# Two chained layer norms computed as one, and two further rewrites at stage seams, in a six-stage Perceiver kernel

### Which function is being tuned?

```python
x = x + L0_xattn(_layernorm(x), ctx, ctx, ...)   # out = ln(attention @ Wo + bo + Qp) * ln_gamma + ln_beta
x = x + L0_attn(_layernorm(x), ...)              # inside: xn = (x - mu) * rsqrt(var + 1e-5) * gamma
x = x + L0_ffn(_layernorm(x), ...)               # inside: normed = ln(x) * w + b; returns normed input + experts
x = x + L1_xattn(_layernorm(x), ctx, ...)        # inside: xn = ln(x) * g_x + b_x
x = x + L1_attn(_layernorm(x), ...)
x = x + L1_ffn(_layernorm(x), ...)
# cross attention: attn = softmax(scores); out = attn @ V   (denominators = sums of exp over the keys)
# L0_ffn returns hidden_states + moe_out, with hidden_states the outer norm of x
```

### Which lines change?

It does three things. (1) Where two norms stand in a row, the second's statistics are no longer taken: the normed copy has mean zero and variance v / (v + eps), so one scale, the root of v * (1 + eps) + eps * eps, does for both. Where the outer norm itself must be kept (in front of the first feed-forward), its own root and scale are made apart, by `keep_first`. (2) The first cross attention's output norm subtracts the mean and multiplies by gamma in one instruction that waits for the mean alone, and multiplies by the root and adds to x in a second. (3) The denominators of the last batch in the first cross attention are spread by a matmul with a matrix of ones and zeros, `placing`, into PSUM, where the reciprocal reads them; the eight DMAs of that batch are gone. The transposes of the next norm stand one loop step earlier.

```diff
-    def moments(self, dve, t, k=0):
+    def moments(self, dve, t):
...
+        if self.inner:
+            pool.tensor_scalar(rstd[:, at], aggr[:, t, 1:2], 1.0 + EPS, EPS * EPS, ALU.mult, ALU.add).then_inc(self.eps_added, 1)
+        else:
+            pool.tensor_scalar(rstd[:, at], aggr[:, t, 1:2], EPS, None, ALU.add).then_inc(self.eps_added, 1)
+        pool.wait_ge(self.eps_added, t + 1)
+        pool.tensor_tensor(rstd[:, at], rstd[:, at], self.core.minus_half[:, 0:1], ALU.pow).then_inc(self.rooted, 1)
+        if self.keep:
+            kept = self.core.next_kept
+            pool.tensor_scalar(kept[:, at], aggr[:, t, 1:2], EPS, None, ALU.add).then_inc(self.kept_added, 1)
+            pool.wait_ge(self.kept_added, t + 1)
+            pool.tensor_tensor(kept[:, at], kept[:, at], self.core.minus_half[:, 0:1], ALU.pow).then_inc(self.kept_rooted, 1)
...
-        if self.keep and k == 0:
-            dve.wait_ge(self.normed[0], t + 1)
-            dve.tensor_tensor(x, x, y, ALU.add).then_inc(self.kept_x, 1)
...
+    def keep_first(self, dve, t):
+
+        _, aggr, _ = self.core.next_work
+        x, kept = self.core.x[:, t, :], self.core.next_kept
+        dve.wait_ge(self.kept_rooted, t + 1)
+        dve.tensor_scalar(self.core.first_normed[:, :], x, aggr[:, t, 0:1], kept[:, t:t + 1], ALU.subtract, ALU.mult).then_inc(self.first, 1)
+        dve.wait_ge(self.first, t + 1)
+        dve.tensor_tensor(x, x, self.core.first_normed[:, :], ALU.add).then_inc(self.kept_x, 1)
...
@@ first cross attention, DMA queue @@
-                move_denominators(B - 1)
@@ first cross attention, TensorE @@
+                def place_denominators(guards):
+
+                    misc_free(guards)
+                    pe.wait_ge(out_taken, B)
+                    pe.wait_ge(setup.sem, setup.at("placing"))
+                    pe.matmul(psM, placing[:, :], o[:, B - 1, :], start=True, stop=True).then_inc(misc.done("d"), 1)
...
-                    for t in at_out(i, 7):
+                    for t in at_out(i, 6):
                         turn_next(t, done)
...
+                place_denominators(G2)
                 project_out(TT - 1, G2)
@@ first cross attention, VectorE @@
                 def out_norm(t):
+                    dve.wait_ge(ln.sem, ln.at("aggr", t))
+                    dve.scalar_tensor_tensor(mixed[:, t, :], mixed[:, t, :], aggr[:, t, 0:1], gam[:, :], ALU.subtract, ALU.mult)\
+                       .then_inc(ln.done("scaled"), 1)
...
+                    dve.scalar_tensor_tensor(core.x[:, t, :], mixed[:, t, :], rstd[:, t:t + 1], core.x[:, t, :], ALU.mult, ALU.add)\
+                       .then_inc(ln.done("x"), 1)
...
                 take_out(B - 1)
-                normalise(B - 1)
+                dve.wait_ge(misc.sem, misc.at("d"))
+                dve.reciprocal(od[:, B - 1, :], psM).then_inc(misc_taken.done("d"), 1)
+                multiply(B - 1, misc_taken.sem, misc_taken.at("d"))
@@ first self-attention, VectorE, each step @@
-                    if i >= 2:
-                        after.scale(dve, i - 2, 1)
...
                     take_o(i, 1)
                     if i >= 1:
-                        after.moments(dve, i - 1, 1)
+                        after.keep_first(dve, i - 1)
@@ first feed-forward, VectorE, at its end @@
-                    for half in range(2):
-                        for t in range(2 * half, 2 * half + 2):
-                            after.scale(dve, t)
-                        for t in range(2 * half, 2 * half + 2):
-                            after.moments(dve, t, 1)
                     for t in range(TT):
-                        after.scale(dve, t, 1)
+                        after.scale(dve, t)
```

More of the change, by code:

```diff
@@ L89, in __init__ @@
         self.next_work = (sb("next_stats", [P, TT, 6]), sb("next_aggr", [P, TT, 2]), sb("next_rstd", [P, TT]))
+        self.next_kept, self.first_normed = sb("next_kept", [P, TT]), sb("first_normed", [P, D])
         self.next_gamma, self.next_beta = sb("next_gamma", [P, DC]), sb("next_beta", [P, DC])
@@ L127, in __init__ @@
         self.gamma, self.beta, self.keep = inner or (None, None, False)
-        self.last = 1 if inner else 0
+        self.inner = inner is not None
         self.loads = DC * sum(name is not None for name in (self.gamma, self.beta))
-        each = lambda name: [core.sem(f"{tag}_{name}{k}") for k in range(self.last + 1)]
-        self.statted, self.aggred, self.eps_added, self.rooted, self.normed = [each(n) for n in
+        self.statted, self.aggred, self.eps_added, self.rooted, self.normed = [core.sem(f"{tag}_{n}") for n in
             ("statted", "aggred", "eps_added", "rooted", "normed")]
+        self.kept_added, self.kept_rooted, self.first = [core.sem(f"{tag}_{n}") for n in ("kept_added", "kept_rooted", "first")]
         self.loaded, self.kept_x = core.sem(f"{tag}_loaded"), core.sem(f"{tag}_kept_x")
@@ L140, in load @@
                     .then_inc(self.loaded, 16)
-    def moments(self, dve, t, k=0):
+    def moments(self, dve, t):
         stats, aggr, _ = self.core.next_work
-        if k:
-            dve.wait_ge(self.normed[0], t + 1)
[L147 to L151, removed]
-        _, aggr, rstd = self.core.next_work
[L153 to L156, removed]
@@ L158, in scale @@
-    def scale(self, dve, t, k=0):
-        _, aggr, rstd = self.core.next_work
-        x, y = self.core.x[:, t, :], self.core.y[:, t, :]
-        dve.wait_ge(self.rooted[k], t + 1)
-        dve.tensor_scalar(y, y if k else x, aggr[:, t, 0:1], rstd[:, t:t + 1], ALU.subtract, ALU.mult).then_inc(self.normed[k], 1)
-        if self.keep and k == 0:
-            dve.wait_ge(self.normed[0], t + 1)
-            dve.tensor_tensor(x, x, y, ALU.add).then_inc(self.kept_x, 1)
+        dve.bn_stats(stats[:, t, :], self.core.x[:, t, :]).then_inc(self.statted, 1)
@@ new lines, in moments, with root @@
+        dve.wait_ge(self.statted, t + 1)
+        dve.bn_aggr(aggr[:, t, :], stats[:, t, :]).then_inc(self.aggred, 1)
+    def root(self, pool, t):
+        _, aggr, rstd = self.core.next_work
+        at = slice(t, t + 1)
+        pool.wait_ge(self.aggred, t + 1)
+        if self.inner:
[9 more added lines that the diff above has]
+            pool.tensor_tensor(kept[:, at], kept[:, at], self.core.minus_half[:, 0:1], ALU.pow).then_inc(self.kept_rooted, 1)
@@ new lines, in scale @@
+    def scale(self, dve, t):
+        _, aggr, rstd = self.core.next_work
+        dve.wait_ge(self.rooted, t + 1)
+        dve.tensor_scalar(self.core.y[:, t, :], self.core.x[:, t, :], aggr[:, t, 0:1], rstd[:, t:t + 1], ALU.subtract, ALU.mult)\
+           .then_inc(self.normed, 1)
+    def keep_first(self, dve, t):
[5 more added lines that the diff above has]
+        dve.tensor_tensor(x, x, self.core.first_normed[:, :], ALU.add).then_inc(self.kept_x, 1)
@@ L167, in turn @@
     def turn(self, pe, t, ps):
-        pe.wait_ge(self.normed[self.last], t + 1)
+        pe.wait_ge(self.normed, t + 1)
         for c in range(DC):
@@ L330, in stage_l0_cross @@
         att = sb("att", [P, BLK, B, N])
+        placing = sb("placing", [P, P])
         CHUNKS = [(0, 3), (3, 6), (6, 9), (9, KT)]
@@ L392, in stage_l0_cross @@
         first = NextNorm(core, "n0")
-        setup = Steps(sem("setup"), "w_lo w5 masks")
+        setup = Steps(sem("setup"), "w_lo w5 masks placing")
         cleared, made, w_hi, bias_hi, bias_lo = sem("cleared"), sem("made"), sem("w_hi"), sem("bias_hi"), sem("bias_lo")
@@ L396, in stage_l0_cross @@
         query_root, blocks_beside = sem("query_root"), sem("blocks_beside")
-        misc = Steps(sem("misc_tensor"), "n0 q0 T0 n1 q1 T1 n2 x0 q2 T2 y0 n3 x1 q3 T3 y1 x2 y2 x3 y3")
+        misc = Steps(sem("misc_tensor"), "n0 q0 T0 n1 q1 T1 n2 x0 q2 T2 y0 n3 x1 q3 T3 y1 x2 y2 d x3 y3")
         misc_taken = Steps(sem("misc_taken"), " ".join(misc.names))
-        ln = Steps(sem("out_norm"), "stats aggr zeroed scaled x")
+        ln = Steps(sem("out_norm"), "stats aggr scaled x")
         ln_root = Steps(sem("out_root"), "var root")
@@ L509, in _ @@
                         out_norm(t)
-                    for k in range(2):
-                        for t in at_out(i, 4 + k):
-                            after.root(pool, t, k)
+                    for t in at_out(i, 4):
+                        after.root(pool, t)
                 out_norm(TT - 1)
-                for k in range(2):
-                    after.root(pool, TT - 1, k)
+                after.root(pool, TT - 1)
             @block.tensor
@@ L594, in turn_first @@
                     misc_free(guards)
-                    pe.wait_ge(first.normed[0], t + 1)
+                    pe.wait_ge(first.normed, t + 1)
                     for c in range(DC):
@@ L623, in project_out @@
                     pe.matmul(psM, core.ones[0:1, :], rows[0:1, 1, :], start=False, stop=True).then_inc(misc.done(f"x{t}"), 1)
+                def place_denominators(guards):
[3 more added lines that the diff above has]
```

(45 more changed lines are left out.)

### Where does the old version spend its time?

The page is one execution under the profiler, slowest core; times in us unless marked ns, Lnnn a source line. Parts: engine busy times, 40 slices in busy tenths (PEclk is TensorE's granted clock), DMA queues, the critical chain, the costliest instruction groups (busy, mean ns, idle before and its releaser), DMA issues. The chain is left out here.

```text
span 1608.4 us, 40756 instructions
## 1 busy us (share of the span) xinstructions
PE 1406.3 (87%) x16750; PEld 1062.4 (66%) x16750; DVE 1020.6 (63%) x2380; ACT 791.0 (49%) x1508; POOL 273.8 (17%) x400
## 2 busy tenths in 40 slices
PE   6999999958967878799999999999999978975798
PEld 5888878825645744477777676777777535665697
DVE  6666666535758658676766667676743235667964
ACT  5676666614426427355555555555554234434621
POOL 3223232212420010021111212121200021301000
PEclk9999999977979989899999999999999999996999
DMA  4114111010225301000001000000001320035500
GB/s 136 49 49 153 54 54 39 7 27 21 95 80 184 115 1 32 1 19 16 19 16 33 11 24 19 16 19 16 2 1 29 129 53 14 14 105 161 168 2 15
DMA packets 55953, 80.25 MB, mean 50 GB/s; under 512 B 9320, under 2 KB 37420, under 8 KB 55772
## 3 DMA queue, kind: packets, MB, share of 16 engines
q1 hardware_dynamic: 55772, 77.65, 15.9%
HBM read 71.86 MB, written 0.52 MB: 45 GB/s over the span
## 5 line engine op out<-in xcount | busy, mean ns | idle before, releaser
L2928 ACT ACTIVATE y<-l1x_psS_loop 128x512 f32<-128x512 f32 (+1 forms) x208 | 124.1, 597 | 234.5 <-PE l1x_psS_loop L2877 226.7
L2895 PE MATMUL l1x_psO_loop<-l1x_ch,l1x_el 128*128 128x193 f16 (+1 forms) x832 | 205.8, 247 | 0.0
L2891 PE MATMUL l1x_psO_loop<-l1x_ch,l1x_eh 128*128 128x193 f16 (+1 forms) x832 | 205.8, 247 | 0.0
L2893 PE MATMUL l1x_psO_loop<-l1x_cl,l1x_eh 128*128 128x192 f16 (+1 forms) x832 | 205.1, 246 | 0.0
L2978 DVE TENSOR_TENSOR l1x_el<-y,l1x_eh 128x512 f16<-128x512 f32 (+1 forms) x208 | 141.0, 680 | 69.7 <-ACT l1x_eh L2929 67.8
L2971 DVE TENSOR_REDUCE l1x_tops<-l1x_psM_loop 128x4 f32<-128x512 f32 (+1 forms) x182 | 122.0, 671 | 95.7 <-PE l1x_psM_loop L2855 95.7
L2877 PE MATMUL l1x_psS_loop<-l1x_qAh,region 128*128 128x512 f16 (+1 forms) x416 | 125.6, 384 | 3.8 <-DVEq L3024 1.7
L2929 ACT ACTIVATE l1x_eh<-l1x_psS_loop 128x512 f16<-128x512 f32 (+1 forms) x208 | 123.1, 592 | 0.0
L691 ACT ACTIVATE l0x_e<-l0x_psS,l0x_rn 128x1024 f32<-128x1024 f32 x104 | 110.6, 1110 | 11.8 <-PE l0x_psS L562 9.5
L2855 PE MATMUL l1x_psM_loop<-region,l1x_qAh 128*128 128x128 f16 (+1 forms) x728 | 98.2, 217 | 16.9 <-DVE l1x_tops L2971 16.9
L2605 POOL TENSOR_SCALAR l1x_rstd<-l1x_aggr 128x1 f32<-128x1 f32 x91 | 30.8, 338 | 458.5 <-DVE l1x_aggr L2595 458.1
(11 more groups left out here) (512 smaller groups left out, 4015.3 us busy)
## 6 DMA issues: line engine op xcount, KB each, us to landing
region<-in_c_l_experts SPq DMA_DIRECT2D x32, 512.0 KB, 4.8
region<-in_c_l_experts SPq DMA_DIRECT2D x36, 384.0 KB, 4.2
region<-in_c_ctx SPq DMA_DIRECT2D x8, 672.0 KB, 4.5
l0x_cA<-in_c_ctxT SPq DMA_DIRECT2D x24, 192.0 KB, 2.5
l0x_cB<-in_c_ctxT SPq DMA_DIRECT2D x48, 96.0 KB, 2.6
region<-in_c_ctx SPq DMA_DIRECT2D x8, 576.0 KB, 4.2
l0x_cA<-in_c_ctxT SPq DMA_DIRECT2D x8, 256.0 KB, 2.9
l0x_cB<-in_c_ctxT SPq DMA_DIRECT2D x16, 128.0 KB, 3.6
```

Of the source, the lines that this page charges most:

```text
L2891: pe.matmul(psO[:, o:o + VW], eh[0:keys, e, cols], ch[0:keys, s, n, 0:VW], start=first, stop=False, skip_group_check=True)
L2893: pe.matmul(psO[:, o + 1:o + VW], eh[0:keys, e, cols], cl[0:keys, s, n, :], start=False, stop=False, skip_group_check=True)
L2895: ins = pe.matmul(psO[:, o:o + VW], el[0:keys, e, cols], ch[0:keys, s, n, 0:VW], start=False, stop=(n == KT - 1), skip_group_check=True)
L2928: act.activation(e32[0:keys, c, :], ps, ACT.Exp)
```

### How long did it take before?

| what | value |
|---|---|
| median of 3 runs (lowest, highest) | 1615.05 us (1612.65, 1615.44) |
| profiled execution: own time, span | 1610.26 us, 1608.4 us |
| busy, share of span: TensorE, VectorE, ScalarE, GpSimd | 87%, 63%, 49%, 17% |
| granted TensorE clock over the span | 0.949 |

### Did it help?

| | before | after |
|---|---|---|
| median | 1614.18 us (4 runs, 1612.65 to 1615.44) | 1595.72 us (4 runs, 1594.27 to 1601.0) |
| profiled execution: own time, span | 1610.26 us, 1608.4 us | 1594.27 us, 1592.4 us |
| granted TensorE clock over the span | 0.949 | 0.955 |

The account below looks back on a forecast made before the run. The prediction took short serial chains at stage ends, where the whole chip waits, as the bound. Savings of 8.3, 2.8 and 3.4 us make 14.5, so 1615.05 us becomes 1600.5 us, range 1594 to 1607.

Parts of the forecast that it names:

- Denominators by matmul: End of the first cross attention: one matmul, estimated 0.9 us with waits, replaces VectorE's 6.20 us DMA wait; saves 5.3 us.
- Two VectorE passes fewer in the output norm: First cross attention's end: two passes behind the root go, at 0.41 us each plus small gaps; saves 0.9 us.
- Second norm at the end of the first cross attention: The second norm goes, from the first scaling at 340.28 to the second at 342.37; saves 2.1 us.
- the step at the first feed-forward: At its end the last transposes follow one scaling behind the last first-norm root; saves 3.4 us.
- First self-attention: At its end, second scaling gone and one pass fewer before the last attention-output copy; saves 2.8 us.
- Its first part: End of the first self-attention: the gap between two scalings, 466.28 to 468.71, goes; saves 2.4 us.
- Its second part: First self-attention: one pass fewer stands before the last copy of the attention output; saves 0.4 us.
- the loop of the first stage: VectorE loses some passes there, but TensorE sets the pace; nothing counted.
- The way to a slower time that was named: Moved seams put two TensorE-bound slices at low clock, 11.5 us each, ending at 1623.5 us; slower by over 0.2%: 0.03.

### Why was the prediction right, and which term was too small?

Main cause: the time came off the serial chains at three stage ends, where TensorE waits. In the traces the three stretches in which the change acts shrank by 18.03 us (163.82 to 145.79), and the medians differ by 18.5 (1614.18 to 1595.72; 13.4 to 21.5 by the interval). Some 15.4 of the 18.03 are waits and passes taken off these chains and out of the first self-attention's loop; the other 2.6 are a higher granted clock of TensorE in that stage. 1600.5 was forecast, with 14.5 saved; the measured time lies in the range of 1594 to 1607, near its lower end.

Denominators by matmul, forecast 5.3 us: with the eight DMAs put back alone the stretch from the last weighing to the next stage grew from 17.18 to 22.43 us, 5.25. Right in kind and in size: a wait of VectorE of 6.20 us for DMAs, 4.93 of them for issuing the eight, became one of 0.96 for a matmul of 0.67.

Two VectorE passes fewer in the output norm, forecast 0.9: with the three passes put back alone the stretch grew by 0.55. The step counted only VectorE's passes. Each of the two new passes took 0.48 us where the old ones took 0.41 to 0.42, and the one that runs beside GpSimd held it up: GpSimd's addition took 0.51 us with it and 0.22 without. So the passes behind the root went from 1.36 us to 0.52, and the time from GpSimd's addition to its root instruction from 0.31 to 0.60.

Second norm at the end of the first cross attention, forecast 2.1: from the statistics of x to the next stage's first issue it was 6.99 us before (338.63 to 345.62) and 4.86 after (334.41 to 339.27), 2.13. At the end of the first feed-forward 3.4 were forecast; the stretch went from 12.28 to 8.62 us, and back to 12.28 with two norms everywhere: 3.66. Both right in size. But the step at the first feed-forward took the last transposes for the end of that chain, and they are not: ScalarE's eight copies run for 2.90 us without a pause from the first transposes on, and the next stage begins 1.22 us behind them, before and after. Counted from VectorE's first addition of the feed-forward's output, the first transposes came 3.40 us sooner (7.43 to 4.03) and the last ones as well (8.93 to 5.53), so that the wrong end gave the right number by luck; the other 0.26 are a first copy 0.47 us behind the first transposes in place of 0.73.

First self-attention, forecast 2.8, measured 6.45: this term was mis-sized, and it makes up the whole difference between 14.5 and 18.0. Its first part, 2.4 for the second norm behind the last tile, holds: from the last addition to x to the next stage it was 7.87 us (464.19 to 472.06) and is 5.21 (454.05 to 459.26), 2.66, of which 0.25 are faster transposes (0.66 to 0.41). Its second part, one pass fewer before the copy of the attention output, was counted once, 0.4; but that copy had a pass in front of it in each step of the loop, and TensorE waited for it at three places: 0.59 us twice, now nothing, which shortens the score matmuls by 0.45 each (1.99 to 1.54), and 1.38 us at the end, now 0.87. That is 1.4. The rest, some 2.6 us, was not in the forecast at all: TensorE's clock. Over the last sixteen projection matmuls the granted clock was 0.70 before and 1.00 after, and they took 5.20 and 3.72 us; half a microsecond of that was given back by the sixteen before (3.69 to 4.20). That makes 1.0 of the 2.6; 0.25 are the faster transposes, and 1.4 came early in the stage. With two norms put back at this one seam the stage grew by 4.82 us: 1.4 in the waits, 2.7 behind the last addition to x, 0.9 in the slow matmuls, and 0.2 less in the stretches before. With two norms put back everywhere it grew by another 1.12: two early stretches took 2.3 us longer, at a clock of 0.81 and 0.73 in place of 0.91 and 0.83 over the same work, and the sixteen matmuls ahead of them 1.1 us less (8.66 in place of 9.80). Which feature of the work ahead sets the level was not tried; shown is that the level moves with it.

No term for the loop of the first stage: its length up to the last weighing scatters between 319.75 and 322.09 us over six traces, with the shortest and the longest both in kernels with one norm. Nothing can be read from it, and nothing was counted.

The way to a slower time that was named, slices at a low granted clock moving onto TensorE-bound work at 11.5 us each: the clock's levels did move, and by 2.6 us in the other direction. The page's slices of the first self-attention still stand at 7 to 9 tenths.

### What carries over to other kernels?

At a stage's end, sum the chain that the next stage waits for, and take everything off it that does not have to be there: a second round of statistics, a DMA that only moves 16 partitions beside each other, a product that needs no root. When a pass is taken out of an in-order engine's loop, look for every place where another engine waits for what stands behind that pass, not only at the last step; and allow for some microseconds, of either sign, where matmuls behind a moved wait change their clock level. A second trace of unchanged stages tells how much of a difference in the total is scatter.

### What did the runs show of the hardware?

TensorE's clock level in one stage followed the work ahead of it repeatably: the sixteen matmuls took 5.20, 5.18 and 5.19 us in the three traces with two norms in that stage and 3.72 us in all three with one. Not every level repeats: the output projection of the first cross attention took 3.75 us in the changed kernel's trace and 3.20 in that of the kernel with two norms at the next stage's end, whose program is the same up to there.

GpSimd's addition on 128 values took 0.51 us when VectorE's two-tensor pass had started 0.05 us before it (332.63 and 332.68), and ended 0.08 us behind that pass; alone it took 0.22. Beside a VectorE pass with one tensor input that had started 0.05 us before it (456.10 and 456.15) it took 0.22 as well. The Trainium skill says on its page "SBUF — State Buffer", section "Who interferes with whom", that a VectorE instruction with two SBUF inputs contends with a GpSimd instruction that reads SBUF; the trace agrees, with 0.51 us beside 0.22.

Stages that no kernel here changed took 1008.04 to 1016.23 us in six traces.
